# Two of sixteen scan inputs made by GpSimd, their decays by ScalarE in PSUM, and the norms' shifts by GpSimd

## The chip, the cores and the metric

One Trainium2 chip, all 8 cores. The batch of 16 images is split over the cores, two images each; the cores run the same program and exchange nothing. The metric is the device time in microseconds (us) of the slowest core. The kernel before took 2024.54 us, the median of three runs (2023.1 to 2036.81).

## What is computed

An image is 128 channels by 64 x 64 positions. It goes through a 1x1 convolution, a 3x3 depthwise convolution and a projection to two halves of 256 channels, `xi` and `z`. The core is a selective scan over the 4096 positions, forward and backward (two directions), with 16 states per channel, then two layer norms over the channels, a gate, two 1x1 convolutions and the shortcut:

```
dA = jnp.exp(dt_t[..., None] * A[None])
hs = hs * dA + (dt_t * x_t)[..., None] * B_t[:, :, None, :]
y_t = jnp.einsum('bkcn,bkn->bkc', hs, C_t)
...
ys = jnp.moveaxis(ys, 0, -1) + Ds[None, :, :, None] * xs
y = ys[:, 0] + ys[:, 1, :, ::-1]
...
y = _ln_cf(y, out_norm_w, out_norm_b)
y = y * _silu(z)
y = _conv1x1(y, out_proj_w, out_proj_b)
y = _ln_cf(y, norm_w, norm_b)
y = _conv1x1(y, fc2_w, fc2_b)
return y + shortcut
```

For each state the recurrence is `h = decay * h + u`, with `decay = exp(dt * A)` and `u = (dt * x) * B`.

## The kernel before

A step of the kernel handles one window of 512 positions in one direction of one image: 2 images x 2 directions x 8 windows make 32 steps, numbered 0 to 31. The 256 channels are two halves of 128 partitions, called a = 0 and a = 1. Every step walks over the states n = 0 to 15 (its slots), and every engine has its own hand-written stream of work per slot; the order on an engine is the order of the code, and semaphores tie the streams together.

For a state, ScalarE makes both halves of the decay into one of four ring slots in SBUF (`decays`, L913). It works two states ahead: in slot n it makes state n + 2, and it waits for the scans of state n - 2 (semaphore `h_ready`), which free the ring slot. VectorE makes u for both halves (`make_u`, L1180: `dtx` in PSUM times the row B in SBUF, into the PSUM bank `u_bank[a]`) and then scans both halves (`scan`, L1184: decay from SBUF, u from PSUM, h into an SBUF ring of four). GpSimd multiplies h of both halves by the row C (`hc`, L1293), and TensorE adds the result, turned, into `y_bank` (L498), three slots behind. VectorE may scan state n only when `hc` of state n - 4 is done.

The rows B and C come by DMA: a pair of states per transfer of 1 MB, `bc_rows` (`load_bc`, L881), issued from ScalarE's queue in each even slot n for the states n + 4 and n + 5. So the pair with states 10 and 11 is issued in slot 6, behind the decays of state 8.

Around this core lie other jobs. TensorE does the convolutions and projections of later rows, and ScalarE their Silu, with an activation table loaded before and after (L1036 to L1042, L1083, L1085). Steps 0 to 5 carry two such units each ("early" and "late"; the early one's Silus stand in ScalarE's slots 5 and 7), steps 6 to 21 one, the rest none. In slots 3 to 5 ScalarE prepares dt of the next step (L895 to L904), GpSimd finishes it in slots 9 to 12 (L1269, L1277), and in slot 15 ScalarE copies `dtx` of the next step to PSUM (`fill_dtx`, L887), which VectorE's first `make_u` of the next step waits for.

The norms run in the steps in which the backward direction completes windows: the first norm in steps 9 to 16 and 25 to 31, the second in steps 10 to 17 and 26 to 31, and the last ones behind the loop, 16 of each. For a norm, VectorE takes the statistics (L1151, L1158) and adds eps (`norm_var`, L1164, two small SBUF operands, right behind the scans of state 5 or 7), GpSimd raises to the power -0.5 (L1254), VectorE makes the shift -mean * rstd (`norm_shift`, L1171, two small SBUF operands, in slot 7 or 9), and ScalarE applies both (`normalize`, L967, slots 8 and 9).

Of the kernel before, what the change touches and what calls it, by code (L numbers as in the profile page):

```python
# [171 lines left out]
def build(nc, d):  # L172

    ctx = ExitStack()
    with ctx:
        def sb(name, shape, dt=F32):
            return ctx.enter_context(nc.sbuf_tensor(name, shape, dt))
# [4 lines left out]
        def sem(name):  # L182
            return ctx.enter_context(nc.semaphore(name))
# [106 lines left out]

        s_decay = sem("decay_ready")
        s_u1 = sem("u1_ready")
        s_u0 = sem("u0_ready")
# [30 lines left out]
        s_ve = [sem("norm1_var_eps"), sem("norm2_var_eps")]  # L324
        s_rstd = [sem("norm1_rstd"), sem("norm2_rstd")]
        s_shift = [sem("norm1_shift"), sem("norm2_shift")]
        s_norm = [sem("norm1_done"), sem("norm2_done")]
# [33 lines left out]

        SETUP_DVE = 6

# [460 lines left out]
        def _(act):  # L824
# [58 lines left out]
            def fill_dtx(s1, a):  # L883

                act.wait_ge(s_dtx, HALVES * s1 + a + 1)
                wait(act, (s_u0, s_u1)[a], s1 * STATES)
                nc.scalar.copy(dtx_bank[a][:, :], dtx[:, a, :]).then_inc(s_fill, 1)  # L887
# [29 lines left out]
            def keep_carry(st, n):  # L917

                s, w = st.s, st.w
                if n == 1:  # L920
                    s, w, n = s - 1, (w - 1) % WINS, STATES + 1
                if s < 0 or w == WINS - 1:
                    return
                end = WIN - 1 if s // WINS % DIRS == 0 else 0
                at = (n - 3) % RING
                act.wait_ge(s_h, s * STATES + n - 1)
                nc.scalar.copy(carry[:, n - 3:n - 1, :], h[:, at:at + 2, :, end]).then_inc(s_carry, 1)

            def total_y(s, p):
# [82 lines left out]
            def step(st):  # L1012

                s, par, nxt = st.s, st.parity, 1 - st.parity
                for n in range(STATES):

                    if n + 2 < STATES:
                        decays(s, n + 2)
                    elif not st.last:
                        decays(s + 1, n + 2 - STATES)  # L1020
                    if n % 2 == 1:
                        keep_carry(st, n)
                    if n % 2 == 0:
# [89 lines left out]
        def _(dve):  # L1113
# [39 lines left out]
            def norm_moments(i, p):  # L1153

                dve.wait_ge(s_stat[i], BLOCKS * (p + 1))
                V.memset(var_eps[i][:, :], EPS).then_inc(s_ve[i], 1)
                for j in range(BLOCKS):
                    V.bn_aggr(moments[i][:, j, :], stats[i][:, j, :]).then_inc(s_mom[i], 1)  # L1158
# [6 lines left out]

            def norm_shift(i, p):

                dve.wait_ge(s_rstd[i], p + 1)

                wait(dve, s_norm[i], p)  # L1170
                V.scalar_tensor_tensor(out=shift[i][:, :], in0=moments[i][:, :, 0], scalar=-1.0, in1=rstd[i][:, :],  # L1171
                                       op0=ALU.mult, op1=ALU.mult).then_inc(s_shift[i], 1)
            def step(st):
# [8 lines left out]
                def scan(n, a, done):  # L1182

                    V.tensor_tensor_scan(h[:, n % RING, a, way], decay[:, n % RING, a, way], u_bank[a][:, way],  # L1184
                                         0.0 if st.fresh else carry[:, n, a:a + 1],
                                         ALU.mult, ALU.add).then_inc(done, 1)

                for n in range(STATES):
# [3 lines left out]
                    if n % 2 == 0:  # L1192
                        dve.wait_ge(s_bc[n // 2 % C_PAIRS], 16 * (2 * s + n // C_RING + 1))
                    wait(dve, s_h1, count)
                    make_u(n, 1, s_u1)
                    wait(dve, s_h, count)
                    if n == 0:
                        dve.wait_ge(s_fill, HALVES * (s + 1))
                    make_u(n, 0, s_u0)
                    if st.post2:  # L1200
                        if n == 7:

                            dve.wait_ge(s_o, 2 * st.p2 + 2)
                            norm_stats(1, o, st.p2)
                            norm_moments(1, st.p2)
                        if n == 9:
                            norm_shift(1, st.p2)
                    if st.post1:
                        if n == 5:
                            norm_moments(0, st.p1)  # L1210
                        if n == 7:
                            norm_shift(0, st.p1)

                    dve.wait_ge(s_u1, count + 1)
                    dve.wait_ge(s_decay, count + 1)
                    wait(dve, s_hc, count - RING + 1)
                    if count >= RING:
                        wait(dve, s_carry, carries_for(count - RING))
                    scan(n, 1, s_h1)
                    dve.wait_ge(s_u0, count + 1)  # L1220
                    scan(n, 0, s_h)
# [15 lines left out]
            norm_var(0, end - 1)  # L1237
            norm_shift(0, end - 1)
            for p in (end - 2, end - 1):
                dve.wait_ge(s_o, 2 * p + 2)  # L1240
                norm_stats(1, o, p)
                norm_moments(1, p)
                norm_var(1, p)
                norm_shift(1, p)


        @block.gpsimd
        def _(pool):
            G = nc.gpsimd

            def inverse_root(i, p):

                pool.wait_ge(s_ve[i], 2 * p + 2)
                G.tensor_tensor(rstd[i][:, :], var_eps[i][:, :], minus_half[:, :], ALU.pow).then_inc(s_rstd[i], 1)  # L1254

            def gate(p, part):
# [27 lines left out]
            def step(st):  # L1284

                for n in range(STATES):
# [3 lines left out]
                    if n % 2 == 0:  # L1290
# [98 lines left out]
```

## Time and profile before

| | |
|---|---|
| median of three runs | 2024.54 us |
| profiled execution | 2018.08 us, span of its slowest core 2016.3 us |
| spans of the 8 cores | 2013.6 to 2016.3 us |
| VectorE busy | 1887.3 us, 94% of the span |
| TensorE (matmul) busy | 1433.6 us, 71% |
| GpSimd busy | 1428.8 us, 71% |
| ScalarE busy | 1282.7 us, 64% |
| mean granted TensorE clock | 0.81 |

Busy time leaves out semaphores and the issue of DMAs. The first scan starts at 99.9 us and the last ends at 1973.5 us; ahead of it lie constants and the first rows, behind it the last two windows' norms and outputs.

### The profile page before, as it was taken

To read this page: it belongs to the slowest core of one execution; us is meant where nothing else is said; L and a number is where in the kernel's file an instruction comes from. 1 tells how busy PE (TensorE), PEld (TensorE's weight loads), DVE (VectorE), ACT (ScalarE), POOL (GpSimd) and SP (SyncE) were. 2 spreads that over 40 slices of the span, in tenths; PEclk is the share of its full clock that TensorE was granted. 3 is DMA by queue.
4 is the path that set the end of the run, shared out by engine and by line. 5 is a ranking of instruction groups with operands and counts; after the bars stand their busy time and mean duration, and the time that the engine had idled before them with its cause. 6 is when DMAs were issued, how large, how long until landed. Compare 5 with 4: busy or idle time off the path is not lost.

```text
span 2016.3 us, 22758 instructions; the slowest of 8 cores (2013.6 to 2016.3 us)
## 1 busy us (share of the span) xinstructions
PE 1433.6 (71%) x7012; PEld 1066.7 (53%) x7012; DVE 1887.3 (94%) x2415; ACT 1282.7 (64%) x2117; POOL 1428.8 (71%) x708
## 2 busy tenths in 40 slices
PE   6788888876677768787777667666676666676555
PEld 5566666655555546565555555544444444444443
DVE  1099999999999999999999999999999999999992
ACT  1378787776666777777777666665555566665552
POOL 0077777777777778777778777777777777777762
PEclk9888989888798888898888888765566677777787
DMA  3487777886787776777777778676767676776651
GB/s 82 124 195 172 182 178 182 197 192 171 172 191 169 162 194 162 171 183 174 189 181 176 180 168 182 177 170 159 161 159 176 145 168 152 175 172 154 160 131 31
DMA packets 149214, 333.56 MB, mean 165 GB/s; under 512 B 47622, under 2 KB 65360, under 8 KB 149092
## 3 DMA queue, kind: packets, MB, share of 16 engines
q10 hardware_dynamic: 71168, 270.55, 60.1%
q1 hardware_dynamic: 77924, 61.56, 10.3%
q8 instruction: 55, 0.90, 0.2%
q14 instruction: 67, 0.55, 0.1%
HBM read 309.01 MB, written 23.07 MB: 165 GB/s over the span
## 4 chain that ended last, share of the span: by engine, by line
DVE 63%; issue 23%; PE 6%; ACT 3%; DMA 1%; DVEq 1%; POOL 1%; ACTq 0%; SPq 0%; POOLq 0%
DVE h L1184 41%; DVE u_bank L1180 19%; DVE stats L1151 2%; PE u_bank L508 2%; ACT decay L913 1%; DVEq L169 1%; DVE shift L1171 1%; POOL hc L1293 1%; PE y_bank L498 1%; PE pre_bank L530 1%; DMA decay<-in_edge_rows 1%; PE post_bank L508 0%; DVE moments L1158 0%; PE dtx_bank L521 0%; PE pre_bank L540 0%
## 5 line engine op out<-in xcount | busy, mean ns | idle before, releaser
L1293 POOL TENSOR_TENSOR hc<-h,bc_rows 128x1024 f32<-128x1024 f32 x512 | 1207.3, 2358 | 461.6 <-DVE h L1184 411.3
L1184 DVE TENSOR_TENSOR_SCAN h<-decay,carry,u_bank 128x512 f32<-128x512 f32 x896 | 1095.3, 1266 | 0.0
L498 PE MATMUL y_bank<-ident,hc 128*128 128x128 f32 x4096 | 662.8, 316 | 336.0 <-POOL hc L1293 326.4
L913 ACT ACTIVATE decay<-dt,A 128x512 f32<-128x512 f32 x1024 | 681.4, 716 | 334.1 <-DVE h L1184 324.1
L498 PEld LDWEIGHTS y_bank<-ident,hc 128*128 128x128 f32 x4096 | 552.6, 164 | 523.5 <-POOL hc L1293 426.7
L1180 DVE TENSOR_TENSOR u_bank<-dtx_bank,bc_rows 128x512 f32<-128x512 f32 x1024 | 653.5, 686 | 59.1 <-ACT dtx_bank L887 59.1
L530 PE MATMUL pre_bank<-xi,low_w 128*48 128x512 f32 x128 | 108.7, 1001 | 126.6 <-ACT xi_out L842 72.7
L508 PE MATMUL pre_bank<-x_halo,conv_w 128*128 128x256 f32 x540 | 141.6, 406 | 23.2 <-DMA x_halo<-in_x 23.2
L1184 DVE TENSOR_TENSOR_SCAN h<-decay,u_bank 128x512 f32<-128x512 f32 x128 | 149.1, 1211 | 0.5 <-ACT decay L913 0.5
L1269 POOL TENSOR_TENSOR dt<-dt_exp,dt_lin 128x512 f32<-128x512 f32 x64 | 81.3, 1271 | 92.0 <-ACT dt_exp L904 92.0
L508 PEld LDWEIGHTS pre_bank<-x_halo,conv_w 128*128 128x128 f32 x540 | 105.4, 207 | 39.1 <-DMA x_halo<-in_x 25.5
L508 PE MATMUL post_bank<-x_halo,conv_w 128*128 128x256 f32 x432 | 110.1, 404 | 6.8 <-ACT xi_out L842 6.8
L530 PEld LDWEIGHTS pre_bank<-xi,low_w 128*48 128x48 f32 x128 | 20.1, 185 | 176.0 <-ACT xi_out L842 92.6
L508 PEld LDWEIGHTS post_bank<-x_halo,conv_w 128*128 128x128 f32 x432 | 83.7, 203 | 20.8 <-issue 9.4
L887 ACT COPY dtx_bank<-dtx 128x512 f32<-128x512 f32 x64 | 37.8, 592 | 88.2 <-DVE u_bank L1180 83.0
L540 PE MATMUL pre_bank<-low_rows,dt_w 16*128 16x512 f32 x128 | 82.3, 726 | 6.3 <-ACT dt_lin L896 5.4
L1277 POOL TENSOR_TENSOR dtx<-dt,xi 128x512 f32<-128x512 f32 x64 | 81.6, 1275 | 0.0
L967 ACT ACTIVATE o<-o,shift,rstd 128x256 f32<-128x256 f32 x64 | 33.3, 592 | 65.6 <-DVE shift L1171 65.6
L895 ACT ACTIVATE dt_exp<-pre_bank,dt_b 128x512 f32<-128x512 f32 x64 | 44.1, 689 | 46.8 <-PE pre_bank L540 46.4
L593 PE MATMUL post_bank<-out_w,gated 128*128 128x256 f32 x232 | 66.5, 416 | 0.0
L521 PE MATMUL pre_bank<-hidden,in_w 128*128 128x256 f32 x216 | 65.1, 456 | 0.0
L498 PE MATMUL post_bank<-ident,o 128*128 128x128 f32 x116 | 26.2, 369 | 46.6 <-ACT o L967 46.6
(116 smaller groups left out, 1323.5 us busy)
## 6 DMA issues: line engine op xcount, KB each, us to landing
bc_rows<-bc_scratch ACTq DMA_DIRECT2D x256, 1024.0 KB, 8.3
xi<-xi_scratch SPq DMA_DIRECT2D x32, 512.0 KB, 6.6
xi_scratch<-xi_out SPq DMA_DIRECT2D x32, 256.0 KB, 6.7
z_scratch<-z_out SPq DMA_DIRECT2D x32, 256.0 KB, 7.1
z_in<-z_scratch SPq DMA_DIRECT2D x16, 512.0 KB, 10.2
x_in<-in_x SPq DMA_DIRECT2D x16, 256.0 KB, 10.3
out<-result SPq DMA_DIRECT2D x16, 256.0 KB, 4.9
x_halo<-in_x SPq DMA_DIRECT2D x28, 128.0 KB, 10.1
```

What stands on the lines that cost most here:

```text
L498: return mm(out, in_, ident[:, :], is_transpose=True, start=start, stop=True, skip_group_check=True)
L508: last = mm(out, conv_w[:, tap, a * P:(a + 1) * P], x_halo[par][:, dy:dy + ROWS, dx:dx + W], start=(tap == 0), stop=False)
L521: last = mm(out, in_w[:, c, cols], hidden[:, c, :], start=(c == 0), stop=(c == HALVES - 1))
L530: last = mm(pre_bank[0:LOW, :], low_w[:, c, :], xi[par][:, c, :], start=(c == 0), stop=(c == HALVES - 1))
L540: mm(pre_bank[:, :], dt_w[:, a * P:(a + 1) * P], low_rows[0:RANK, :], start=True, stop=True).then_inc(s_dtp, 1)
L593: mm(out, gated[:, c, j * P:(j + 1) * P], out_w[:, c, :], start=(c == 0), stop=False)
L913: last = run(decay[:, n % RING, a, :], dt[s % 2][:, a, :], ACT.Exp, scale=A[:, s // WINS % DIRS, a, n:n + 1])
L1180: V.tensor_tensor(u_bank[a][:, :], dtx_bank[a][:, :], bc_rows[:, 0, n % C_RING, :], ALU.mult).then_inc(done, 1)
L1184: V.tensor_tensor_scan(h[:, n % RING, a, way], decay[:, n % RING, a, way], u_bank[a][:, way], 0.0 if st.fresh else carry[:, n, a:a + 1], A ...
L1269: G.tensor_tensor(dt[par][:, a, :], dt_exp[:, a, :], dt_lin[:, a, :], ALU.add).then_inc(s_dt, 1)
L1277: G.tensor_tensor(dtx[:, a, :], dt[par][:, a, :], xi[par][:, a, :], ALU.mult).then_inc(s_dtx, 1)
L1293: G.tensor_tensor(hc[:, n % RING, :, :], h[:, n % RING, :, :], bc_rows[:, 1, n % C_RING, :].rearrange("p (a n) -> p a n", a=1).broadcast_t ...
```

## The change

It touches states 6 and 10 of every step (`SWAPPED`), 64 states of 512. Their u is made by GpSimd, both halves in one instruction, into the SBUF ring slot in which their decay would have been; their decay is made by ScalarE into the PSUM banks in which their u would have been, so that the scan reads one operand from PSUM and one from SBUF as before, in the other order. GpSimd makes u of state n + 3 behind `hc` of state n. ScalarE can write the decay of half a only when the scan of state n - 1 has read the bank, so it waits for that scan, and it stands in the slot just before. The shift of both norms goes from VectorE to GpSimd, in two instructions behind the power.

```
+SWAPPED = (6, 10)
...
+            def swapped_decays(s, n):
+
+                for a, freed in ((1, s_h1), (0, s_h)):
+                    act.wait_ge(freed, s * STATES + n)
+                    run(u_bank[a][:, :], dt[s % 2][:, a, :], ACT.Exp,
+                        scale=A[:, s // WINS % DIRS, a, n:n + 1]).then_inc(s_sdecay, 1)
...
                     if n + 2 < STATES:
-                        decays(s, n + 2)
+                        if n + 2 not in SWAPPED:
+                            decays(s, n + 2)
                     elif not st.last:
                         decays(s + 1, n + 2 - STATES)
                     if n % 2 == 1:
                         keep_carry(st, n)
+                    if n + 1 in SWAPPED:
+                        swapped_decays(s, n + 1)
...
             def norm_moments(i, p):
 
                 dve.wait_ge(s_stat[i], BLOCKS * (p + 1))
+                wait(dve, s_shift[i], p)
                 V.memset(var_eps[i][:, :], EPS).then_inc(s_ve[i], 1)
...
-            def norm_shift(i, p):
-
-                dve.wait_ge(s_rstd[i], p + 1)
-
-                wait(dve, s_norm[i], p)
-                V.scalar_tensor_tensor(out=shift[i][:, :], in0=moments[i][:, :, 0], scalar=-1.0, in1=rstd[i][:, :],
-                                       op0=ALU.mult, op1=ALU.mult).then_inc(s_shift[i], 1)
...
-                    V.tensor_tensor_scan(h[:, n % RING, a, way], decay[:, n % RING, a, way], u_bank[a][:, way],
+                    rows = decay[:, n % RING, a, way], u_bank[a][:, way]
+                    if n in SWAPPED:
+                        rows = rows[::-1]
+                    V.tensor_tensor_scan(h[:, n % RING, a, way], rows[0], rows[1],
                                          0.0 if st.fresh else carry[:, n, a:a + 1],
                                          ALU.mult, ALU.add).then_inc(done, 1)
...
-                    dve.wait_ge(s_u1, count + 1)
-                    dve.wait_ge(s_decay, count + 1)
+                    plain = plain_before(count + 1)
+                    if n in SWAPPED:
+                        done = swapped_before(count)
+                        dve.wait_ge(s_su, done + 1)
+                        dve.wait_ge(s_sdecay, HALVES * done + 1)
+                    else:
+                        dve.wait_ge(s_u1, plain)
+                        dve.wait_ge(s_decay, plain)
...
                 G.tensor_tensor(rstd[i][:, :], var_eps[i][:, :], minus_half[:, :], ALU.pow).then_inc(s_rstd[i], 1)
+                wait(pool, s_norm[i], p)
+                pool.wait_ge(s_rstd[i], p + 1)
+                G.tensor_tensor(var_eps[i][:, :], moments[i][:, :, 0], minus_one[:, :], ALU.mult).then_inc(s_neg[i], 1)
+                pool.wait_ge(s_neg[i], p + 1)
+                G.tensor_tensor(shift[i][:, :], var_eps[i][:, :], rstd[i][:, :], ALU.mult).then_inc(s_shift[i], 1)
...
+            def make_u(st, n):
+
+                pool.wait_ge(s_bc[n // 2 % C_PAIRS], 16 * (2 * st.s + n // C_RING + 1))
+                G.tensor_tensor(decay[:, n % RING, :, :], dtx[:, :, :],
+                                bc_rows[:, 0, n % C_RING, :].rearrange("p (a n) -> p a n", a=1).broadcast_to((P, HALVES, WIN)),
+                                ALU.mult).then_inc(s_su, 1)
...
+                    if n + 3 in SWAPPED:
+                        make_u(st, n + 3)
```

The rows left out are the counts of the semaphores, a constant of -1, the waits of the second half, and the calls that go away. Before, ScalarE's stream has this in a step with an early unit, from the decays of state 7 in slot 5 to the transfer of slot 6 (`h_ready` counts scanned states):

```order
L913 ACTIVATE decay<-dt,A 128x512 [waits h_ready]
L913 ACTIVATE decay<-dt,A 128x512
L927 COPY carry<-h 128x4 [waits h_ready]
L1036 ACT_TABLE_LOAD
L850 ACTIVATE hidden<-post_bank 128x512 [waits z_projected,conv_ready]
L1038 ACT_TABLE_LOAD
L902 ACTIVATE dt_exp<-dt_exp 128x1024 [waits dt_abs_ready]
L904 ACTIVATE dt_exp<-dt_exp 128x1024 [waits dt_exp_ready]
L913 ACTIVATE decay<-dt,A 128x512 [waits h_ready]
L913 ACTIVATE decay<-dt,A 128x512
L881 DMA bc_rows<-bc_scratch 128x2x1024 [waits hc_ready,b_and_c_stored]
```

Now the decays of state 6 have left slot 4, and the two instructions into `u_bank` stand behind the carry of slot 5, each with a wait of its own (`h1_ready` counts scans of half 1):

```order
L929 ACTIVATE decay<-dt,A 128x512 [waits h_ready]
L929 ACTIVATE decay<-dt,A 128x512
L943 COPY carry<-h 128x4 [waits h_ready]
L949 ACTIVATE u_bank<-dt,A 128x512 [waits h1_ready]
L949 ACTIVATE u_bank<-dt,A 128x512 [waits h_ready]
L1062 ACT_TABLE_LOAD
L866 ACTIVATE hidden<-post_bank 128x512 [waits z_projected,conv_ready]
L1064 ACT_TABLE_LOAD
L918 ACTIVATE dt_exp<-dt_exp 128x1024 [waits dt_abs_ready]
L920 ACTIVATE dt_exp<-dt_exp 128x1024 [waits dt_exp_ready]
L929 ACTIVATE decay<-dt,A 128x512 [waits h_ready]
L929 ACTIVATE decay<-dt,A 128x512
```

What moved: the Silu, the dt work, the decays of state 8 and the transfer of the B and C rows now stand behind a wait for the scans of state 5.

GpSimd's stream before, in a step with both norms, from `hc` of state 3 to `hc` of state 9:

```order
L1293 TENSOR_TENSOR hc<-h,bc_rows 128x1024 [waits y_added,h_ready]
L1293 TENSOR_TENSOR hc<-h,bc_rows 128x1024 [waits y_added,b_and_c_pair2_loaded,h_ready]
L1293 TENSOR_TENSOR hc<-h,bc_rows 128x1024 [waits y_added,h_ready]
L1254 TENSOR_TENSOR rstd<-var_eps,minus_half 128x4 [waits norm1_var_eps]
L1293 TENSOR_TENSOR hc<-h,bc_rows 128x1024 [waits y_added,b_and_c_pair3_loaded,h_ready]
L1293 TENSOR_TENSOR hc<-h,bc_rows 128x1024 [waits y_added,h_ready]
L1254 TENSOR_TENSOR rstd<-var_eps,minus_half 128x4 [waits norm2_var_eps]
L1293 TENSOR_TENSOR hc<-h,bc_rows 128x1024 [waits y_added,b_and_c_pair0_loaded,h_ready]
L1293 TENSOR_TENSOR hc<-h,bc_rows 128x1024 [waits y_added,h_ready]
```

And now, from `hc` of state 3:

```order
L1333 TENSOR_TENSOR hc<-h,bc_rows 128x1024 [waits y_added,h_ready]
L1314 TENSOR_TENSOR decay<-dtx,bc_rows 128x1024 [waits b_and_c_pair3_loaded]
L1333 TENSOR_TENSOR hc<-h,bc_rows 128x1024 [waits y_added,b_and_c_pair2_loaded,h_ready]
L1333 TENSOR_TENSOR hc<-h,bc_rows 128x1024 [waits y_added,h_ready]
L1282 TENSOR_TENSOR rstd<-var_eps,minus_half 128x4 [waits norm1_var_eps]
L1285 TENSOR_TENSOR var_eps<-moments,minus_one 128x4 [waits norm1_rstd,norm1_done]
L1287 TENSOR_TENSOR shift<-var_eps,rstd 128x4 [waits norm1_mean_negated]
L1333 TENSOR_TENSOR hc<-h,bc_rows 128x1024 [waits y_added,b_and_c_pair3_loaded,h_ready]
L1333 TENSOR_TENSOR hc<-h,bc_rows 128x1024 [waits y_added,h_ready]
L1314 TENSOR_TENSOR decay<-dtx,bc_rows 128x1024 [waits b_and_c_pair1_loaded]
L1282 TENSOR_TENSOR rstd<-var_eps,minus_half 128x4 [waits norm2_var_eps]
L1285 TENSOR_TENSOR var_eps<-moments,minus_one 128x4 [waits norm2_rstd]
```

What moved: an instruction as long as `hc` stands behind `hc` of state 3 and of state 7, the second behind a wait for the transfer that ScalarE issues in slot 6 (`b_and_c_pair1`), and each power is followed by two more small instructions that read SBUF.

## Rows read from the trace of the kernel before

**Rows 1.** The page's part 1: busy us and instructions of each engine

```profile
PE 1433.6 (71%) x7012; PEld 1066.7 (53%) x7012; DVE 1887.3 (94%) x2415; ACT 1282.7 (64%) x2117; POOL 1428.8 (71%) x708
```

**Rows 2.** Busy time by stretch: us, then PE, PEld, DVE, ACT, POOL, clock, DMA

```profile
100.00:439.00 339.00, 276.61 (x1441) 213.49 (x1440) 339.00 (x386) 259.53 (x409) 254.79 (x120) 0.91 0.81 185
668.00:1113.00 445.00, 336.04 (x1803) 252.42 (x1802) 444.68 (x623) 328.40 (x547) 340.59 (x174) 0.89 0.75 179
```

**Rows 3.** VectorE's groups by line: busy us, mean ns, idle before by releaser

```profile
L1184 DVE TENSOR_TENSOR_SCAN h<-decay,carry,u_bank 128x512 f32<-128x512 f32 x896 | 1095.3, 1266 | 0.0
L1180 DVE TENSOR_TENSOR u_bank<-dtx_bank,bc_rows 128x512 f32<-128x512 f32 x1024 | 653.5, 686 | 59.1 <-ACT dtx_bank L887 59.1
L1171 DVE SCALAR_TENSOR_TENSOR shift<-moments,rstd 128x4 f32<-128x4 f32 x32 | 23.8, 743 | 3.4 <-POOL rstd L1254 3.4
```

**Rows 4.** VectorE's timeline, states 5 and 6 of step 2: start, length

```profile
228.89 2.45 DVE L1184 TENSOR_TENSOR_SCAN h<-decay,carry,u_bank 128x512 f32<-128x512 f32 x2
231.25 1.28 DVE L1180 TENSOR_TENSOR u_bank<-dtx_bank,bc_rows 128x512 f32<-128x512 f32 x2
232.42 2.46 DVE L1184 TENSOR_TENSOR_SCAN h<-decay,carry,u_bank 128x512 f32<-128x512 f32 x2
234.78 1.28 DVE L1180 TENSOR_TENSOR u_bank<-dtx_bank,bc_rows 128x512 f32<-128x512 f32 x2
```

**Rows 5.** Timeline of all engines in step 14, which has both norms

```profile
936.03 2.36 POOL L1293 TENSOR_TENSOR hc<-h,bc_rows 128x1024 f32<-128x1024 f32 x1 [0.28 <-DVE h L1184]
...
937.06 1.39 DVE L1151 BATCH_NORM_STATS2 stats<-o 128x6 f32<-128x256 f32 x4
...
938.78 0.13 DVE L1171 SCALAR_TENSOR_TENSOR shift<-moments,rstd 128x4 f32<-128x4 f32 x1
...
941.19 0.14 DVE L1164 TENSOR_TENSOR var_eps<-var_eps,moments 128x4 f32<-128x4 f32 x1
...
944.96 2.35 POOL L1293 TENSOR_TENSOR hc<-h,bc_rows 128x1024 f32<-128x1024 f32 x1 [0.30 <-DVE h L1184]
945.98 1.34 DVE L1171 SCALAR_TENSOR_TENSOR shift<-moments,rstd 128x4 f32<-128x4 f32 x1
```

**Rows 6.** GpSimd's groups by line

```profile
L1293 POOL TENSOR_TENSOR hc<-h,bc_rows 128x1024 f32<-128x1024 f32 x512 | 1207.3, 2358 | 461.6 <-DVE h L1184 411.3 <-PE y_bank L498 50.3
L1277 POOL TENSOR_TENSOR dtx<-dt,xi 128x512 f32<-128x512 f32 x64 | 81.6, 1275 | 0.0
L1262 POOL TENSOR_TENSOR gated<-gated,z_in 128x512 f32<-128x512 f32 x32 | 40.6, 1271 | 3.1 <-ACT gated L946 3.1
L1254 POOL TENSOR_TENSOR rstd<-var_eps,minus_half 128x4 f32<-128x4 f32 x32 | 32.4, 1013 | 18.6 <-DVE var_eps L1164 18.6
```

**Rows 7.** ScalarE's groups by line

```profile
L913 ACT ACTIVATE decay<-dt,A 128x512 f32<-128x512 f32 x1024 | 681.4, 716 | 334.1 <-DVE h L1184 324.1 <-ACT low_rows L867 5.7 <-DMA bc_rows<-bc_scratch 3.2
L887 ACT COPY dtx_bank<-dtx 128x512 f32<-128x512 f32 x64 | 37.8, 592 | 88.2 <-DVE u_bank L1180 83.0 <-POOL dtx L1277 5.1
L902 ACT ACTIVATE dt_exp<-dt_exp 128x1024 f32<-128x1024 f32 x32 | 33.9, 1061 | 0.1
```

**Rows 8.** ScalarE's timeline, slots 5 to 9 of step 2 (ACTq: issue of a DMA)

```profile
229.09 0.19 ACT L927 COPY carry<-h 128x4 f32<-128x4 f32 x1
229.30 1.28 ACT L1036 ACT_TABLE_LOAD   x1
...
233.66 0.37 ACTq L881 DMA_DIRECT2D bc_rows<-bc_scratch  x1
234.56 2.55 ACT L913 ACTIVATE decay<-dt,A 128x512 f32<-128x512 f32 x4
...
241.41 1.34 ACT L913 ACTIVATE decay<-dt,A 128x512 f32<-128x512 f32 x2
...
242.65 1.32 ACT L913 ACTIVATE decay<-dt,A 128x512 f32<-128x512 f32 x2
```

**Rows 9.** The transfers of `bc_rows` issued from 439 to 609 us (steps 6 to 8)

```profile
DMA to landing us min/median/max: 6.6/8.5/12.1
```

**Rows 10.** The same from 668 to 1090 us (steps 10 to 16)

```profile
DMA to landing us min/median/max: 6.2/9.0/14.5
```

**Rows 11.** Who waited for whom: us in total, times, longest us

```profile
ACT dtx_bank L887 <- DVE u_bank L1180: 83.0, 31, 2.8
```

More of the change, by code:

```diff
@@ L158, in carries_for, with swapped_before, plain_before @@
     return carries_before(s) + (n // 2 + 1 if s % WINS < WINS - 1 else 0)
+def swapped_before(count):
+    s, n = divmod(count, STATES)
+    return s * len(SWAPPED) + sum(m < n for m in SWAPPED)
+def plain_before(count):
+    return count - swapped_before(count)
 def blocks_of(window):
@@ L214, in build @@
         minus_half = sb("minus_half", [P, BLOCKS])
+        minus_one = sb("minus_one", [P, BLOCKS])
         x_halo = [sb(f"x_halo{i}", [P, ROWS + 2, W + 2]) for i in range(2)]
@@ L291, in build @@
         s_decay = sem("decay_ready")
+        s_sdecay = sem("decay_in_psum_ready")
+        s_su = sem("u_in_sbuf_ready")
         s_u1 = sem("u1_ready")
@@ L325, in build @@
         s_rstd = [sem("norm1_rstd"), sem("norm2_rstd")]
+        s_neg = [sem("norm1_mean_negated"), sem("norm2_mean_negated")]
         s_shift = [sem("norm1_shift"), sem("norm2_shift")]
@@ L360, in build @@
         ]
-        SETUP_DVE = 6
+        SETUP_DVE = 7
         block = ctx.enter_context(nc.Block())
@@ L885, in fill_dtx @@
                 act.wait_ge(s_dtx, HALVES * s1 + a + 1)
-                wait(act, (s_u0, s_u1)[a], s1 * STATES)
+                wait(act, (s_u0, s_u1)[a], plain_before(s1 * STATES))
                 nc.scalar.copy(dtx_bank[a][:, :], dtx[:, a, :]).then_inc(s_fill, 1)
@@ L1118, in _ @@
             V.memset(minus_half[:, :], -0.5).then_inc(s_setup_dve, 1)
+            V.memset(minus_one[:, :], -1.0).then_inc(s_setup_dve, 1)
             dve.wait_ge(s_first, 16 * len(first_constants))
@@ L1193, in step @@
                         dve.wait_ge(s_bc[n // 2 % C_PAIRS], 16 * (2 * s + n // C_RING + 1))
[L1194 to L1199, printed above, removed]
+                    if n not in SWAPPED:
+                        wait(dve, s_h1, count)
+                        make_u(n, 1, s_u1)
+                        wait(dve, s_h, count)
+                        if n == 0:
+                            dve.wait_ge(s_fill, HALVES * (s + 1))
+                        make_u(n, 0, s_u0)
                     if st.post2:
@@ L1205, in step @@
                             norm_moments(1, st.p2)
-                        if n == 9:
-                            norm_shift(1, st.p2)
                     if st.post1:
@@ L1210, in step @@
                             norm_moments(0, st.p1)
-                        if n == 7:
-                            norm_shift(0, st.p1)
-                    dve.wait_ge(s_u1, count + 1)
-                    dve.wait_ge(s_decay, count + 1)
+                    plain = plain_before(count + 1)
[6 more added lines that the diff above has]
+                        dve.wait_ge(s_decay, plain)
                     wait(dve, s_hc, count - RING + 1)
@@ L1219, in step @@
                     scan(n, 1, s_h1)
-                    dve.wait_ge(s_u0, count + 1)
+                    if n in SWAPPED:
+                        dve.wait_ge(s_sdecay, HALVES * (done + 1))
+                    else:
+                        dve.wait_ge(s_u0, plain)
                     scan(n, 0, s_h)
@@ L1237, in _ @@
             norm_var(0, end - 1)
-            norm_shift(0, end - 1)
             for p in (end - 2, end - 1):
@@ L1243, in _ @@
                 norm_var(1, p)
-                norm_shift(1, p)
         @block.gpsimd
```

## Prediction

> **What bounds the kernel now.** I read the page's busy shares first: VectorE 94%, no other engine over 71% [rows 1]. Then busy time by stretch, to see whether the 94% is the same everywhere: from 100 to 439 us VectorE is busy for all 339 us, and in the steps with both norms for 444.68 of 445 [rows 2]. VectorE is the bound from the first scan to the last, and waits for nobody; the missing 6% are the start and the tail. What leaves its stream shortens the loop, until something it waits for is late. Its groups show two scans and two u's per state [rows 3]; the timeline shows what they really take, since neighbours overlap: the u pair starts at 231.25 and the scans at 232.42, 1.17 us later, the next u pair at 234.78, 2.36 after that, so a state takes 3.53 us [rows 4].
>
> **What leaves VectorE.** In 64 states the u pair goes: 64 x 1.17 = 75 us. The shifts are 32 instructions, 23.8 us [rows 3]. One found GpSimd idle and took 0.13 us. Another began at 945.98, 1 us into an `hc` of 944.96 + 2.35 = 947.31, and ended at 947.32 [rows 5]. So a VectorE instruction with two SBUF operands that meets a running GpSimd instruction waits for its end; the u's and scans, with one operand in PSUM, do not (686 ns on average, though `hc` runs for most of the loop [rows 3, 6]). With 0.13 for the short ones, 23.8 us are 16 long and 16 short. The short ones hide half their time under neighbours, so I count 21 us. Together 96 us.
>
> The Trainium skill (SBUF — State Buffer, Who interferes with whom) says that a VectorE instruction with two SBUF inputs contends with a GpSimd instruction that reads SBUF, and the one that starts second blocks fully. By that rule, the trace agrees (the 1.34 us shift), and the swapped scans, with one input in PSUM, stay free of it.
>
> **What is added, and what hides it.**
>
> The swapped scan has the same kinds of operands in the other order. No row shows it; u is made with its first operand in PSUM at the normal rate, so I take the scan's 1.18 us; the bound above is a port wait of up to one `hc`.
>
> GpSimd's u is as wide as `hc`: 64 x 2.36 = 151 us [rows 6]. In a step with both norms it then has 18 x 2.36 + 6 x 1.27 (dt, dtx, gate) + 2 x 1.01 = 52 us, and four small products. Widths 512 and 1024 at 1.27 and 2.36 us leave 0.19 us for a width of 4; the power's 1.01 is the upper bound [rows 6]. I take 0.2, and some 0.5 for both with their semaphores: about 53 us of a step that lasted 61.4 (16 x 3.53 + 1.4 for each of two statistics + 1.3 for a shift + 0.7). It fits, but waits for transfers now count.
>
> ScalarE writes the decay of half 1 while VectorE scans half 0 of the state before, and half 0 under the next scan. An Exp takes 0.72 us [rows 7] (0.59 as a copy to PSUM) and has 1.18 less the tail of the scan: both fit with 0.3 us to spare, if ScalarE is free. The price is that ScalarE's in-order stream stands until the scans of state 5 (and 9) are done, while it used to run up to two states ahead. Three things are queued behind it.
>
> (1) Steps 0 to 5, with table loads. Step 2 of before: the scans of state 5 end at 228.89 + 2.45 = 231.34 [rows 4]. The table load that began at 229.30 [rows 8] now begins after 231.34 + 0.05 + 0.72 = 232.1, 2.8 later. The decays of state 8 end at 234.56 + 1.34 + 2.8 = 238.7. VectorE scans 6 at 231.25, 7 at 234.8 and wants 8 at 238.3: 0.4 us of stall. The Silus end at 241.41 + 2.8 = 244.2, decays of 11 and carry at 245.7, the first decay of 10 at 246.45, and the scan wants it at 238.75 + 3.53 + 2.36 = 244.65: 1.8 us more. The transfer with row B of state 10, issued at 233.66 [rows 8], now goes at 236.5, lands 8.4 us later at 244.9, and GpSimd's u is ready at 247.3: 2.6. So about 2.5 us of stall against 2.34 gained: these 6 steps give 15 us back.
>
> (2) The other steps. ScalarE's chain is short enough, the transfer is not. Count from the end of state 5's scans. The issue follows Exp (0.72) and the dt Exp (1.06 [rows 7]) at 1.85; landing after a median of 8.5 [rows 9]; u after 2.36: 12.7. The scan wants it at 2.36 - 0.06 + 3 x 3.53 = 12.9. The median just fits, but landings reach from 6.6 to 12.1, so I take 1.1 us on average for 12 steps. With statistics in state 7 the scan wants it at 14.6, against 2.5 + 9.0 + 2.36 = 13.9 [rows 10]: 0.4 on average for 14 steps. Together 18 us. The u of state 6 has a pair issued four slots ahead and does not bind.
>
> (3) The step's end in steps 10 to 17. ScalarE's filling of `dtx` waited 2.7 us each time for VectorE (83.0 us in 31 times) [rows 11]. Normalising o began behind the shift in slot 9, ahead of state 9's scans; now it stands behind them, some 3 us later, and GpSimd's dt and dtx come 3 us later behind the second u. The slack is used up, and I take 0.5 us for 8 steps: 4 us.
>
> GpSimd, late after the first u, can be inside an `hc` when VectorE adds eps behind state 5 (0.14 us, two SBUF operands, just ahead of the `hc` today [rows 5]). In steps 10 to 17 the pair for state 6 comes late enough for that; half of these adds at 1.5 us: 6 us. Behind state 7 GpSimd is done 0.8 us earlier. In the tail three norms get two small GpSimd products for one of VectorE: 1.5 us.
>
> **Sum.** 96 - 15 - 18 - 4 - 6 - 1.5 = 52 us (51.5). Against the profiled execution of 2018.1 that is 1966. The runs' median is 6.4 us above it, so against it 1973.
>
> **The rivals.**
>
> All hidden. If transfers land at the lower end (6.2 to 6.6 us [rows 9, 10]), only (1) costs: 96 - 15 = 81 us, 1943; with that hidden too, 1928. For it: the medians just fit; against it: ScalarE in step 2 is busy through slots 5 to 9.
>
> The swap gives nothing. Each swapped state waits as long as the u pair took, because the transfer is late everywhere and ScalarE never gets ahead again: only the shifts remain, 21 us, 2003. For it: the early steps by the sum above; against it: ScalarE idled 334 us ahead of decays [rows 7].
>
> Slower: GpSimd takes the port from the adds of eps. If the small products take as long as the power (1.01 us each), GpSimd's two per norm put `hc` of state 6 1.6 us later, over the add behind state 7; the add then waits for that `hc`, and if the next one, already released, goes first, for that as well: 2.4 us. For all 29 adds in the loop that is 29 x 2.4 = 70 us, 2043. It decides only from the point at which GpSimd is more than 0.8 us later than I put it at state 7 and loses every arbitration. By the same rule of the Trainium skill (SBUF — State Buffer) the loser blocks for the whole instruction; the trace shows that for one `hc`, never for two in a row.
>
> **Chances.** My forecast, 1950 to 1992: 0.62. All hidden or nearly, 1925 to 1950: 0.14. The swap gives nothing, 1992 to 2010: 0.17. The port, up to 2043: 0.07. The range for 8 in 10 takes the forecast and reaches half into either neighbour: 1942 to 2003. About 1% is what a measurement of this kernel can tell from no change, here 20 us. Faster by more than that, below 2004: 0.14 + 0.62 + most of the third, 0.12 = 0.88, less 0.02 for what I don't see, 0.86. Within 1%: 0.10. Slower: 0.04.
>
> **What would show each step.** Scans of 1.27 us and none long in states 6 and 10; no u group of VectorE in them. The period of a step without norms at 54.3 to 55.5 instead of 56.6 us, but about 56.6 in steps 0 to 5. VectorE's waits, which are none today, should name ScalarE's Exp into `u_bank` and GpSimd's u, mostly for state 10 and hardly for state 6. GpSimd's waits should name the `bc_rows` transfer. The add of eps (L1164 now) should be 0.14 us with a few of 1 us or more; the two small GpSimd products near 0.2. Wrong would be: GpSimd's small products near 1 us, stalls ahead of state 6, or stalls at the step's start in every step.

## The result and the profile after

| | before | after |
|---|---|---|
| median | 2024.42 us (4 runs) | 1974.89 us (4 runs, 1965.03 to 1977.15) |
| profiled execution | 2018.08 us | 1977.15 us |
| spans of the 8 cores | 2013.6 to 2016.3 us | 1940.1 to 1975.1 us |
| first scan to last scan | 1873.6 us (core 7, the slowest) | 1830.9 us (core 0, the slowest), 1796.8 us (core 3, the fastest) |

The ratio is 0.973, 95% interval [0.968, 0.978]: 2.7% faster, 50 us. The cores, level before, are now up to 35 us apart. The page's part 1 of the kernel after, its slowest core (against [rows 1]):

```profile
PE 1456.8 (74%) x7012; PEld 1098.8 (56%) x7012; DVE 1795.9 (91%) x2256; ACT 1271.1 (64%) x2117; POOL 1585.1 (80%) x836
```

VectorE is busy for 91 us less, near the 96 of the count, but 91% instead of 94% of the span: it waits now. Its groups by line after, on core 0 (against [rows 3]):

```profile
L1208 DVE TENSOR_TENSOR_SCAN h<-decay,carry,u_bank 128x512 f32<-128x512 f32 x784 | 955.8, 1259 | 20.7 <-ACT carry L943 20.3 <-issue 0.4
L1201 DVE TENSOR_TENSOR u_bank<-dtx_bank,bc_rows 128x512 f32<-128x512 f32 x896 | 568.5, 679 | 58.2 <-ACT dtx_bank L903 58.2
L1208 DVE TENSOR_TENSOR_SCAN h<-u_bank,carry,decay 128x512 f32<-128x512 f32 x112 | 136.5, 1259 | 21.1 <-POOL decay L1314 16.3 <-ACT carry L943 3.7 <-issue 1.1
...
L1192 DVE TENSOR_TENSOR var_eps<-var_eps,moments 128x4 f32<-128x4 f32 x32 | 7.4, 231 | 0.3
```

The swapped scan (third row) takes the 1259 ns of the others: the order of its operands costs nothing. But VectorE stood still for 20.7 us ahead of plain scans and 21.1 ahead of swapped ones (4.1 and 2.8 more in the smaller groups of scans without carry), where there was nothing before. The releasers are two: GpSimd's u (`decay L1314`), and `carry L943`, ScalarE's copy of the last column of h, which the prediction counts as work of ScalarE but nowhere as something that VectorE waits for. GpSimd's and ScalarE's groups of the same core (against [rows 6, 7]):

```profile
L1314 POOL TENSOR_TENSOR decay<-dtx,bc_rows 128x1024 f32<-128x1024 f32 x64 | 151.2, 2362 | 69.1 <-DMA bc_rows<-bc_scratch 61.2 <-PE y_bank L514 7.8
...
L1285 POOL TENSOR_TENSOR var_eps<-moments,minus_one 128x4 f32<-128x4 f32 x32 | 6.5, 203 | 4.5
L1287 POOL TENSOR_TENSOR shift<-var_eps,rstd 128x4 f32<-128x4 f32 x32 | 6.5, 203 | 2.5
```

```profile
L949 ACT ACTIVATE u_bank<-dt,A 128x512 f32<-128x512 f32 x128 | 87.7, 691 | 225.9 <-DVE h L1208 225.9
```

I added up VectorE's idle time between first and last scan by step, from the timelines of all cores (core 0 / core 3, in us): steps 0 to 5, 14.8 / 13.5; steps 6 to 8, 2.3 / 0; steps 9 to 17, 31.9 / 5.3; steps 18 to 31, 0.3 / 0.3. Core 3's loop lost 76.8 us with 19.1 of idle time, so what left VectorE is worth 76.8 + 19.1 = 96 us, as counted. The cores differ mostly in steps 9 to 17: 26.6 of the 30.2 us between these two.

**Steps 0 to 5.** ScalarE's timeline on core 3, slots 5 to 7 of step 3 (cut), and VectorE's beside it:

```profile
292.98 2.54 ACT L929 ACTIVATE decay<-dt,A 128x512 f32<-128x512 f32 x4
295.44 0.18 ACT L943 COPY carry<-h 128x4 f32<-128x4 f32 x1
```

```profile
292.78 1.28 DVE L1201 TENSOR_TENSOR u_bank<-dtx_bank,bc_rows 128x512 f32<-128x512 f32 x2
295.75 2.45 DVE L1208 TENSOR_TENSOR_SCAN h<-decay,carry,u_bank 128x512 f32<-128x512 f32 x2 [1.69 <-ACT carry L943]
```

The scan of state 8 could have begun at about 294. Its own decays are the first two of the four Exps, ended by 294.3. It waits for the carry copy of slot 7, which frees the ring slot of h and stands behind the decays of 9 as well. That is 1.7 us per step ahead of state 8, where the prediction had 0.4, by the decays.

**Steps 11 to 17 on the slow cores.** SyncE's timeline on core 0 of the kernel after, then the same chain on the other engines (step 11 starts with the scan at 715.43):

```profile
706.93 0.37 SPq L454 DMA_DIRECT2D out<-result  x1
707.47 1.21 SPq L429 DMA_DIRECT2D xi<-xi_scratch  x1
...
710.77 3.49 SPq L432 DMA_DIRECT2D dt_b<-in_dt_b  x1
```

```profile
694.50 2.06 ACT L990 ACTIVATE o<-o,shift,rstd 128x256 f32<-128x256 f32 x4
...
706.22 0.69 ACT L964 ACTIVATE result<-post_bank,fc_b 128x512 f32<-128x512 f32 x1
...
715.43 2.44 DVE L1208 TENSOR_TENSOR_SCAN h<-decay,carry,u_bank 128x512 f32<-128x512 f32 x2
...
725.41 3.62 PE L546 MATMUL pre_bank<-xi,low_w 128*48 128x512 f32 x4 [11.63 <-DMA dt_b<-in_dt_b]
...
729.07 0.58 ACT L883 COPY low_rows<-pre_bank 48x512 f32<-48x512 f32 x1 [9.07 <-PE pre_bank L546]
...
730.16 0.37 ACTq L897 DMA_DIRECT2D bc_rows<-bc_scratch  x1
...
733.86 0.18 ACT L943 COPY carry<-h 128x4 f32<-128x4 f32 x1
...
734.18 2.45 DVE L1208 TENSOR_TENSOR_SCAN h<-decay,carry,u_bank 128x512 f32<-128x512 f32 x2 [4.51 <-ACT carry L943]
...
742.88 2.36 POOL L1314 TENSOR_TENSOR decay<-dtx,bc_rows 128x1024 f32<-128x1024 f32 x1 [7.21 <-PE y_bank L514]
...
745.32 2.46 DVE L1208 TENSOR_TENSOR_SCAN h<-u_bank,carry,decay 128x512 f32<-128x512 f32 x2 [3.52 <-POOL decay L1314]
```

The window that step 11 prepares for its successor is loaded behind the store of a finished output (L454), and the store waits for ScalarE's `result` in slot 12. The same rows before:

```profile
699.58 0.60 ACT L967 ACTIVATE o<-o,shift,rstd 128x256 f32<-128x256 f32 x1 [4.64 <-DVE shift L1171]
...
711.40 0.69 ACT L941 ACTIVATE result<-post_bank,fc_b 128x512 f32<-128x512 f32 x1
...
712.11 0.37 SPq L438 DMA_DIRECT2D out<-result  x1
...
724.23 2.44 DVE L1184 TENSOR_TENSOR_SCAN h<-decay,carry,u_bank 128x512 f32<-128x512 f32 x2
...
726.18 3.29 PE L530 MATMUL pre_bank<-xi,low_w 128*48 128x512 f32 x4 [6.45 <-DMA dt_b<-in_dt_b]
```

Before, the loads went out 11.6 us ahead of the step's start (712.65 against 724.23); after, 8.0 ahead (707.47 against 715.43), about one slot of 3.5 us less. The delay comes from slot 9, where normalising o (L990) now stands behind the decays of state 10, which wait for the scans of state 9: it began 24.7 us ahead of the step's end before and 20.9 ahead after, and `result` follows it by 11.8 and 11.7 us. On core 0 the loads now land 4 to 10 us into steps 11 to 15, where it was 3 at most. ScalarE stands for 9 us at `low_rows`, and behind it stand decays, carry copy and the B/C pairs. The pair of states 6 and 7, sent at 730.16, landed at 742.81, and GpSimd's u of state 6 waits in the code for that pair alone: it began at 742.88, so `y_bank`, which its row names, isn't what held it. These waits, ahead of states 4 and 6, are 25.4 of the 31.9 us. Of the rest 6.0 lie ahead of state 14: there the carry copy of slot 13 stands behind two table loads, a Silu and `result`, another wait that the prediction doesn't have.

Core 3's loads leave just as late, 8.0 us ahead, but land 1 to 3 us into steps 11 to 15, and VectorE hardly waits there. What differs between the cores is thus how long the loads take (the `xi` load of step 11: 11.2 us on core 0, 6.8 on core 3); why isn't shown.

### The profile page after: what moved, and what is told of

The parts are those of the page before. It is cut to its first block, busy times and chain, and to the rows that moved or that the text cites. A ratio compares the mean times of both kernels' runs of the same rounds, so it can differ in the third digit from the quotient of the medians.

```text
span 1975.1 us, 22693 instructions; the slowest of 8 cores (1940.1 to 1975.1 us)
## 1 busy us (share of the span) xinstructions
PE 1456.8 (74%) x7012; PEld 1098.8 (56%) x7012; DVE 1795.9 (91%) x2256; ACT 1271.1 (64%) x2117; POOL 1585.1 (80%) x836
## 4 chain that ended last, share of the span: by engine, by line
DVE 43%; issue 18%; PE 12%; ACT 11%; POOL 7%; DMA 6%; SPq 1%; ACTq 1%; DVEq 1%; POOLq 0%
DVE h L1208 29%; DVE u_bank L1201 12%; POOL hc L1333 5%; DMA dt_b<-in_dt_b 4%; ACT decay L929 3%; PE y_bank L514 3%; ACT u_bank L949 2%; PE u_bank L524 2%; DVE stats L1178 2%; PE pre_bank L546 1%; ACT o L990 1%; PE post_bank L514 1%; ACTq L897 1%; DVEq L181 1%; DMA decay<-in_edge_rows 1%
## 5 line engine op out<-in xcount | busy, mean ns | idle before, releaser
L1208 DVE TENSOR_TENSOR_SCAN h<-decay,carry,u_bank 128x512 f32<-128x512 f32 x784 | 955.8, 1259 | 20.7 <-ACT carry L943 20.3
L514 PE MATMUL y_bank<-ident,hc 128*128 128x128 f32 x4096 | 674.6, 321 | 278.4 <-POOL hc L1333 264.8
L514 PEld LDWEIGHTS y_bank<-ident,hc 128*128 128x128 f32 x4096 | 570.5, 166 | 454.6 <-POOL hc L1333 353.4
L929 ACT ACTIVATE decay<-dt,A 128x512 f32<-128x512 f32 x896 | 589.9, 713 | 94.8 <-DVE h L1208 84.6
L1201 DVE TENSOR_TENSOR u_bank<-dtx_bank,bc_rows 128x512 f32<-128x512 f32 x896 | 568.5, 679 | 58.2 <-ACT dtx_bank L903 58.2
L949 ACT ACTIVATE u_bank<-dt,A 128x512 f32<-128x512 f32 x128 | 87.7, 691 | 225.9 <-DVE h L1208 225.9
L1314 POOL TENSOR_TENSOR decay<-dtx,bc_rows 128x1024 f32<-128x1024 f32 x64 | 151.2, 2362 | 69.1 <-DMA bc_rows<-bc_scratch 61.2
L1208 DVE TENSOR_TENSOR_SCAN h<-u_bank,carry,decay 128x512 f32<-128x512 f32 x112 | 136.5, 1259 | 21.1 <-POOL decay L1314 16.3
L1208 DVE TENSOR_TENSOR_SCAN h<-decay,u_bank 128x512 f32<-128x512 f32 x112 | 129.7, 1198 | 4.1 <-ACT carry L943 3.6
L524 PEld LDWEIGHTS post_bank<-x_halo,conv_w 128*128 128x128 f32 x432 | 86.6, 210 | 19.8 <-issue 8.0
L537 PE MATMUL post_bank<-hidden,in_w 128*128 128x256 f32 x216 | 61.5, 435 | 18.0 <-ACT hidden L866 16.7
```

Of the source, the lines that this page charges most:

```text
L514: return mm(out, in_, ident[:, :], is_transpose=True, start=start, stop=True, skip_group_check=True)
L524: last = mm(out, conv_w[:, tap, a * P:(a + 1) * P], x_halo[par][:, dy:dy + ROWS, dx:dx + W], start=(tap == 0), stop=False)
L929: last = run(decay[:, n % RING, a, :], dt[s % 2][:, a, :], ACT.Exp, scale=A[:, s // WINS % DIRS, a, n:n + 1])
L949: run(u_bank[a][:, :], dt[s % 2][:, a, :], ACT.Exp, scale=A[:, s // WINS % DIRS, a, n:n + 1]).then_inc(s_sdecay, 1)
L1201: V.tensor_tensor(u_bank[a][:, :], dtx_bank[a][:, :], bc_rows[:, 0, n % C_RING, :], ALU.mult).then_inc(done, 1)
L1208: V.tensor_tensor_scan(h[:, n % RING, a, way], rows[0], rows[1], 0.0 if st.fresh else carry[:, n, a:a + 1], ALU.mult, ALU.add).then_inc(do ...
```

## The experiments

The idle times are VectorE's between first and last scan, added up as above.

**The shifts alone**, and **the swap alone.**

```
- SWAPPED = (6, 10)
+ SWAPPED = ()
```

> The changed kernel with no swapped states: only the norms' shifts go to GpSimd. If the prediction's term holds (16 shifts that waited for an hc, 1.3 us each), the loop from first to last scan shrinks by 21 us and the tail grows by 2.5: 2024.4 - 18.5 = 2006, on all cores alike, since VectorE still waits for nobody. If the shifts' place only moved a wait (normalising later, so the stores and next windows later), VectorE shows waits and the time is above 2010.

Measured: 2006.94 us, ratio 0.990 [0.989, 0.992], idle 1.1 us. The shifts' move is worth 19 us by itself (21 less 2 of the tail), as the sum had it.

```
- (GpSimd) var_eps = -mean; shift = var_eps * rstd
+ (VectorE) shift = -mean * rstd, in slot 7 or 9, as before the change
```

> The changed kernel with the shifts back on VectorE: only states 6 and 10 are swapped. If the parts add up, 21 us of VectorE come back and the tail's 2.5 go: about 1993, with the cores still 20 to 35 us apart, since the store of a window still stands ahead of the next window's loads. If it is GpSimd's extra small products that make the cores' stalls (the norm's chain through GpSimd), the cores come together and the time is under 1985.

Measured: 2040.66 us, ratio 1.006 [1.005, 1.008]. The swap alone is slightly slower than the kernel before, and both theories fall. VectorE's groups by line of this kernel, and a shift with what GpSimd does just before it:

```profile
L1198 DVE SCALAR_TENSOR_TENSOR shift<-moments,rstd 128x4 f32<-128x4 f32 x32 | 49.1, 1534 | 20.0 <-POOL rstd L1295 20.0
...
L1191 DVE TENSOR_TENSOR var_eps<-var_eps,moments 128x4 f32<-128x4 f32 x32 | 11.6, 361 | 0.3
```

```profile
769.37 1.01 POOL L1295 TENSOR_TENSOR rstd<-var_eps,minus_half 128x4 f32<-128x4 f32 x1
770.35 2.34 POOL L1341 TENSOR_TENSOR hc<-h,bc_rows 128x1024 f32<-128x1024 f32 x1
770.42 2.29 DVE L1198 SCALAR_TENSOR_TENSOR shift<-moments,rstd 128x4 f32<-128x4 f32 x1 [0.96 <-POOL rstd L1295]
```

Against [rows 3] the shift's busy time doubled (49.1 us for 23.8), and VectorE waited 20.0 us for the power ahead of it. GpSimd, one u of 2.36 us later, gives the power late, and its next `hc` starts with the power's end, so the shift meets it at its beginning and waits for all of it: 19 of the 32 took 2.1 to 2.3 us, ten met the end of an `hc` and took about 0.5. On top of the swap the shifts' move is worth 2041 - 1975 = 66 us, alone 19. The two parts of the change don't add up: the second takes away what the first brings.

**The store behind the loads.**

```
- SyncE, per step: store of the finished window; loads of the next step's window
+ SyncE, per step: loads of the next step's window; store kept from the step before
```

> The changed kernel; SyncE stores a finished window behind the next step's window loads, not ahead of them. Theory: the loads are issued 3.6 us later in the step than before (8.0 in place of 11.6 us ahead of its start) because they queue behind the store, which waits for ScalarE's slot 12; ScalarE then stands at the copy of the low ranks, and the B and C rows and carries come late. Then VectorE's stalls ahead of states 4 and 6 in steps 9 to 17 go (25 us on core 0, near none on core 3), all cores end within 10 us of each other, and the slowest takes 1945 to 1952. Rival: the B and C transfers themselves are slow while eight cores run, or GpSimd is; then the stalls and 1970 to 1975 stay.

Measured: 1962.87 us, ratio 0.969 [0.967, 0.970], spans 1946.9 to 1956.8 us, less gain than expected: 20 to 31 us of idle time remain on every core. But the idle time ahead of states 4 and 6 in steps 9 to 17 is gone on all eight cores, and with it most of their spread. This shows the chain of steps 11 to 17. TensorE's wait for the window in the list of waits, us in all, times and longest, of the kernel after (core 0) and of this one (its slowest core, 2):

```profile
PE pre_bank L546 <- DMA dt_b<-in_dt_b: 70.5, 14, 11.6
```

```profile
PE pre_bank L553 <- DMA dt_b<-in_dt_b: 11.2, 2, 8.0
```

Some of the gain came back: the idle time ahead of state 10 was 3 to 12 us per core, 2 to 6 in the changed kernel.

> The kernel before, with one edit: SyncE stores a finished window behind the next step's window loads instead of ahead of them. Theory (the late window loads are a wait that the change brought in, since before it they landed 1 to 2 us after a step's start, inside the cover): no change, 2022 to 2027. Rival (the order on SyncE cost time before too, and the gain of the same edit behind the change, 12 us, has nothing to do with the swap): 2012 to 2016.

The same edit on the kernel before: 2025.9 us, ratio 1.000 [0.998, 1.001]. The order on SyncE cost nothing until the swap made `result` late. The wait is the change's own, not an old one.

**The carry copy earlier**: the copies of slots 7 and 11 go two slots ahead, right behind the swapped decays, that of slot 13 ahead of the Silu of slot 12.

```
+ if n + 1 in SWAPPED: swapped_decays(n + 1); keep_carry(n + 2)
```

> The changed kernel; ScalarE copies the carries of states 4 and 5 and of 8 and 9 right behind the swapped decays (not one slot pair later), and those of 10 and 11 ahead of slot 12's Silu. Theory: in steps 0 to 5 the scan of state 8 waits not for its decays but for the carry copy of slot 7 (1.7 us each), and in steps 10 to 17 the scan of state 14 for that of slot 13 (0.5 to 1.6 us each). Then about 6 x 1.3 + 5 = 12 us go on every core: 1963. Rival: decays and Silus are what is late; then nothing moves, 1975.

Measured: 1973.12 us, ratio 0.973 [0.970, 0.976]. The idle time ahead of state 8 fell from 10 us to 3, ahead of state 14 from 6 to 0, so the carry copy was what these scans waited for. The time did not move to the 1963 expected. Ahead of state 10 in the first six steps it rose from 2 to 10 or more: the total there is 13 to 18 us as before. Removing one wait brought out the next, GpSimd's late u, which the prediction had there.

**The changed kernel again, and without the swap in the first six steps**, side by side.

```
+ def swaps(s): return () if UNITS[s][0] is not None else (6, 10)
```

> The changed kernel again, unchanged, as the yardstick for the three runs beside it. Both theories: 1975 us (its own times so far go from 1965 to 1977), cores out of step by about 35 us between the shortest and the longest span.

> The changed kernel with the swap left out of the first six steps (their decays of states 6 and 10 are made in SBUF and their scan input by VectorE as before); the other 26 steps swap. Theory (the early swaps pay 2 x 1.17 = 2.3 us a step and lose 2.3 to 2.5 in waits ahead of states 8, 10 and 6): no change, 1972 to 1978, and VectorE's idle time in steps 0 to 5 falls from about 14 us to about 0 on every core. Rival (the waits there would come in any case, from the setup of those steps): the idle time stays at 10 or more and the time rises by 14 us, to 1989.

Measured: 1975.84 us (ratio 0.974 [0.967, 0.980]) and 1968.52 us (0.972 [0.968, 0.975]). The intervals overlap: no difference that can be told. In the profiles the idle time in steps 0 to 5 fell from 14.6 to 1.4 us on core 0 (to 3 at most on the others), and a step there lasts 56.6 us without the swap and 56.4 with it. The twelve swaps in these steps buy nothing, 14 us gained and 14 lost.

> The changed kernel with the store moved behind the window loads and no swap in the first six steps; the waits ahead of states 10 and 14 stay. Theory (the store edit takes away the waits ahead of states 4 and 6, the missing early swaps cost what they gained): 1958 to 1964, as the store edit alone. Rival (the early swaps cost more than they gain, since two runs without them read 1943 on the least disturbed cores): 1950 to 1956.

Both edits: 1962.84 us, ratio 0.968 [0.965, 0.971], the 1962.87 of the store edit alone. It says the same again.

**A better kernel.** Four edits together, then a third swap.

```
+ def swaps(s): return (14,) if UNITS[s][0] is not None else (6, 10)
+ store behind the loads; carry copies ahead of the decays
+ if n == 5 and 6 in swaps(s): load_bc(s, par, 5)   # ahead of swapped_decays(s, 6)
```

> Four edits together. SyncE stores a finished window behind the next step's window loads; the first six steps swap state 14 alone, the others 6 and 10; the carry copy is issued ahead of the exponentials where it was behind them; the B and C rows of states 10 and 11 are sent for ahead of the decays of state 6. Theory: from the 1963 of the store moved alone, 6 x 1.2 = 7 off for the single early swap against two that lost what they gained, 5 to 10 off ahead of states 10 and 14: 1945 to 1952, VectorE idle under 10 us on every core. Rival (what a wait loses in one place comes back at the next, as the earlier carry copy alone showed): 1960 to 1965 with stalls of 15 us or more.

Measured: 1946.01 us, ratio 0.960 [0.956, 0.963], idle 10 to 12 us on every core, spans 1934 to 1941 us. The list of waits of its slowest core has, beside the 58 us of the start, seven waits at step starts:

```profile
DVE u_bank L1223 <- ACT dtx_bank L914: 67.7, 8, 58.6
```

In the first six steps these are 7 us: with state 14 swapped, GpSimd's u stands ahead of its `dtx` for the next step. That swap too gives back there what it gains.

> The kernel of e7_best with a third swapped state, 14, in the ten steps that have no window to begin or finish (6 to 8 and 18 to 24). Theory (VectorE is the bound there and stood still for 0 to 2 us): 10 x 1.17 = 12 us less than e7_best. Rival (GpSimd, with 16 products of 2.3 us and three of 2.36 in a step of 53 us, and ScalarE behind it, are full): the steps stay at 54 us or grow, the same time as e7_best or up to 20 us more.

Measured, with (6, 10, 14) in steps 6 to 8 and 18 to 24: 1934.51 us, ratio 0.956 [0.951, 0.961]. These steps went from 54.2 to 53.0 us, 1.2 each, as the u pair says. It is the lowest median of all kernels here, 40 us under the change.

> The kernel of e8_best3 with the third swap, of state 14, in every step but the first six (there it is the only one): 16 steps more than e8_best3. Theory (VectorE is still the bound in these steps: it stands still for 1 us of 58 there, and GpSimd has 4 to 6 us a step to spare): 16 x 1.17 = 19 us less, some of it lost at step ends, 1917 to 1925. Rival (in a step with two gates, two sums and two small products GpSimd has no room for a third product of 2.36 us, and state 0 of the next step waits for its copy): 1932 to 1945.

With (6, 10, 14) in all steps but the first six: 1936.98 us, ratio 0.957 [0.953, 0.961], not better. Step lengths fell to 57 us from 57.7, not by 1.2, and VectorE waits 9 to 13 us per core ahead of state 14 in steps 9 to 17. The longest of these waits on core 3, step 11, on ScalarE, GpSimd and VectorE:

```profile
765.47 2.36 POOL L1340 TENSOR_TENSOR decay<-dtx,bc_rows 128x1024 f32<-128x1024 f32 x1
...
769.63 0.69 ACT L981 ACTIVATE result<-post_bank,fc_b 128x512 f32<-128x512 f32 x1
...
771.45 1.29 ACT L966 ACTIVATE u_bank<-dt,A 128x512 f32<-128x512 f32 x2
...
772.31 2.46 DVE L1232 TENSOR_TENSOR_SCAN h<-u_bank,carry,decay 128x512 f32<-128x512 f32 x2 [4.51 <-issue]
```

GpSimd's u was ready at 767.83. The decay of half 1, the first of ScalarE's two Exps, ended at about 772.1, behind `result` and the Silu of slot 12, and the scan began 0.2 us later. Taking for each such wait which of the two ended last, ScalarE's Exp accounts for 6.5 to 12.7 us per core and GpSimd's u for 0 to 2.7. So ScalarE's stream is the limit there, though GpSimd has little room as well: from 1000 to 1173 us on core 2 it is busy for 163.36 us of 173.

## Why the prediction was right in its sum and wrong in some of its steps

The prediction had 1973, measured 1974.9; in the profiled frame 1966 against 1977.2. That the medians agree to 2 us is luck: the profiled execution before was the one at 2018.1, 6.4 us under its median, the one after the slowest of its four. The sum measured, by the prediction's own terms on core 0: 96 - 14.8 (steps 0 to 5) - 34.5 (the other steps) - 3 (eps) - 2.7 (tail) = 41 us, 2018.1 - 41 = 1977, the profiled time. The prediction had 52. It came within 11 us because errors cancelled: 23 us of waits that it had and that weren't there (terms 2 and 3, the adds) stand against 31 that it didn't have.

- **What left VectorE, 96 us**: shown, 96 by core 3. But the working took shifts and swap as independent; the runs with one part each show a gain of 19 us and a loss of 14 (against 2026.35 beside them), where both together gain 50.
- **Term (1), 15 us**: 13.5 to 16.5 over the eight cores, and the run without the early swaps shows that they come from the swap. The place was wrong. The step that failed: 0.4 us ahead of state 8, by the decays, and the rest ahead of state 10. It was 1.7 ahead of state 8 by the carry copy, and the remainder, 0.5 to 1 us, split between states 6 and 10. The wait ahead of state 10 was real but hidden behind the first: with the carry copy earlier it came to 10 to 14 us in these six steps.
- **Term (2), 18 us**: the largest miss among its terms. From step 6 on VectorE waited 0 to 3 us per core ahead of state 10. The chain of times held; the step that failed is the landing time in it. On core 0 the transfer left 1.8 us after the scans of state 5 in light steps, as worked out (1.85). In step 8 it took 10.5 us and the scan waited 2.3, as the sum would have it. But in steps 18 to 24 it took 6.6 to 7.0 us, where the sum put the median of steps 6 to 8, 8.5 [rows 9]: u was ready at most 11.2 us after the scans of state 5, and the scan due at 12.5 to 13.0. Where landings stayed slow, as on core 7 of the kernel with the store edit (8.2 to 9.7 us in these steps), the wait was there, 9 us from step 6 on. All transfers issued from 1210 to 1480 us (steps without norms), core 0, before and after:

```profile
DMA to landing us min/median/max: 6.9/8.0/10.4
```

```profile
DMA to landing us min/median/max: 5.0/5.6/10.0
```

- **The u of state 6, which "does not bind"**: it did. In steps 9 to 17 core 0 waited 17.3 us ahead of state 6, 16.0 of them for this u, since its pair is sent behind ScalarE's stand at `low_rows`. By the prediction's own signs, stalls ahead of state 6 were to show it wrong, and the waits were to lie mostly ahead of state 10; core 0 has 19.8 us ahead of state 6 and 4.2 ahead of state 10 (core 3: 1.3 and 2.1).
- **Term (3), 4 us for filling `dtx`**: none. The delay of normalising o that it names was real; it went to the store and not to `dtx`. VectorE's only wait for `dtx_bank` is the one at the start (58.2 us, 1 time).
- **The adds of eps, 6 us**: 3 us on core 0 (7.4 for 4.4), none on core 3 and 5 on core 1. Most took 0.14 us; on core 0 four took 0.85 to 0.88. Core 0, GpSimd and VectorE, step 11:

```profile
751.43 4.70 POOL L1333 TENSOR_TENSOR hc<-h,bc_rows 128x1024 f32<-128x1024 f32 x2
...
752.94 0.88 DVE L1192 TENSOR_TENSOR var_eps<-var_eps,moments 128x4 f32<-128x4 f32 x1
```

- **The tail, 1.5 us**: 2.7 between the slowest cores (from the last scan's end to the span's end, 42.8 to 45.5), 2.3 in the median of the eight.
- **Missed altogether**: SyncE's store ahead of the window loads. The prediction followed ScalarE's delay to its own queue's DMAs and to GpSimd, not to SyncE, which waits for `result`. This path, put at nothing, is the largest error of all. It cost 25 us on the slowest core, and the carry copy ahead of state 14 another 6. The store edit shows the first, the earlier carry copy the second.
- **The rivals.** All hidden: the fast cores came nearest to it (1940 to 1945), and the kernel of four edits comes within 3 us of its 1943. The swap gives nothing: right for the first six steps; and where the shifts stay on VectorE it costs 14 us. GpSimd's small products near 1 us: they took 203 ns. The port does decide where the shift stays on VectorE: there it cost 69 us (49.1 + 20.0), which is that rival's mechanism, one GpSimd instruction long, on another instruction.

The Trainium skill (SBUF — State Buffer, Who interferes with whom) has the instruction that starts second blocked in full. The shift at 770.42 of the swap alone agrees: it began 0.07 us after an `hc` of 2.34 us and took 2.29.

## What to carry to other kernels

When work moves to an engine that keeps an in-order stream, follow its new waits into every queue that waits for it, SyncE's included: a store that waits for a late result holds back all loads behind it, and the price appears a step later on another engine. Cost two edits also without each other: here the swap alone was slower than no change, since the other edit takes away what it collides with. Swap only in the stages that have room; where ScalarE already carries two units, the gain goes straight into waits.

## What was unexpected of the hardware

- **The port is given back after one instruction.** In the rows above the add began at 752.94 within the first of two `hc`, of which the second was already released and ran without a gap. The add ended at 753.82, 17 ns after the first `hc`, and didn't wait for the second. On the eight cores 18 adds took over 0.2 us; each ended 16 to 23 ns after the GpSimd instruction that it met, with another right behind it. The rival's rule of two in a row was seen nowhere. But its size for one add nearly was: an add that met a GpSimd instruction near its beginning took 1.93 us (core 1), and 2.26 in the swap alone.
- **The same transfers of 1 MB landed sooner after the change**: from 1210 to 1480 us 5.6 instead of 8.0 us in the median on core 0 (above), 5.6 to 7.3 instead of 7.3 to 8.5 over the cores. Their step 21 starts up to 35 us apart there, 3 us before, and one may guess that their transfers meet less. The kernel with the store edit, 9 us apart, had 5.8 to 9.0. But the kernel of four edits, 3 us apart, had 5.8 to 7.6. Being out of step is then not the whole reason, and the cause stays open.
